# Transformer stack on eight cores: first halves of two head groups ahead of their second halves, and the first tokens' cross-attention queries inside the self-attention

### Which function is being tuned?

```python
def _mha(q_in, k_in, v_in, Wq, Wk, Wv, bv, causal):
    q = jnp.einsum('bsd,hde->bhse', q_in, Wq)
    k = jnp.einsum('btd,hde->bhte', k_in, Wk)
    v = jnp.einsum('btd,hde->bhte', v_in, Wv) + bv[None, :, None, :]
    scale = HEAD ** (-0.5)
    scores = jnp.einsum('bhse,bhte->bhst', q, k) * scale
    if causal:
        mask = jnp.tril(jnp.ones((S, T), dtype=bool))
        scores = jnp.where(mask, scores, -jnp.inf)
    p = jax.nn.softmax(scores, axis=-1)
    ...
x = input_tensor
sa = _mha(x, x, x, Wq1, Wk1, Wv1, bv1, causal=True)
x = _layernorm(sa + input_tensor, g1, be1)
ca = _mha(x, encoder_output, encoder_output, Wq2, Wk2, Wv2, bv2, causal=False)
x = _layernorm(x + ca, g2, be2)
ffn = jax.nn.relu(x @ Wf1 + bf1) @ Wf2 + bf2
x = _layernorm(x + ffn, g3, be3)
...
x = x + _L0_xattn_ref(_layernorm(x, axis=-1), ctx_1024, ...)   # the block above
x = x + _L0_ffn_ref(_layernorm(x, axis=-1), ...)               # linear + low rank
x = x + _L1_xattn_ref(_layernorm(x, axis=-1), ctx_1024, ctx_1024, ...)
x = x + _L1_ffn_ref(_layernorm(x, axis=-1), ...)               # gated experts
return x
```

### What does the change do?

The self-attention goes through eight phases, pairs of group and half: (0,0), (0,1), (1,0), (1,1), (2,0), (3,0), (2,1), (3,1). Chunk 0's norm, transposes and cross queries move from group 3's second half into phase (2,1); its pack (store, load) and its eight xmax operations with the transpose of their result (xneg) move into phase (3,1), and its buffers move to places that are free by then. Maxima are spread anew; the statistics semaphores follow the new order. The DMA queue's program is written out in the order of the phases; the load of wf2 now comes behind those of the low-rank matrices. The time keys of the late plan are set anew, and some WARM counts are cut. No arithmetic is changed. The diff, cut:

```diff
--- before.py
+++ after.py
...
-LAST_MAX_AT, NEG_AT, PV_LAG, OUT_AT, STEP_WEIGHT, ROW_WEIGHT, EARLY_MAXIMA = 6, 9, 3, 3, 600, 100, 8
-EVAC_AT, HALF_OUT_AT, CONTEXT_AT, CONTEXT2_AT, NORM_AT, TURN_AT, QUERY_AT, QUERY_PARTS_AT, MASKS_AT = 18, 21, 2, 1, 28, 42, 45, 45, 1
+LAST_MAX_AT, NEG_AT, PV_LAG, EVAC_AT, OUT_AT, STEP_WEIGHT, ROW_WEIGHT, EARLY_MAXIMA = 6, 9, 3, 2, 5, 600, 100, 8
+CONTEXT_AT, CONTEXT2_AT, NORM_AT, TURN_AT, QUERY_AT, QUERY_PARTS_AT, MASKS_AT, XMAX_AT, XNEG_AT = 2, 1, 6, 19, 21, 23, 2, 9, 25
+
+
+
+PHASES = [(0, 0), (0, 1), (1, 0), (1, 1), (2, 0), (3, 0), (2, 1), (3, 1)]
+PHASE_STEPS = [(n, tt, half) for n, half in PHASES for tt, c in STEPS if c == half]
+PHASE_UNITS = [(n, tt, c, j) for n, tt, c in PHASE_STEPS for j in range(GRP)]
+PHASE_FIRST = {phase: min(u for u, (n, _, c, _) in enumerate(PHASE_UNITS) if (n, c) == phase) for phase in PHASES}
+
+DIAGONAL = [(n, tt) for n, tt, c in PHASE_STEPS if c == tt // 4]
...
 def maxima_places():
     places = {}
-    units = len(STEPS) * GRP
-    steps_work = [STEP_WEIGHT + 512 * (c + 1) - max(P * tt, 512 * c) for tt, c in STEPS for _ in range(GRP)]
+    unit_work = [STEP_WEIGHT + 512 * (c + 1) - max(P * tt, 512 * c) for _, tt, c, _ in PHASE_UNITS]
+    rest = half_order(0, 1)[EARLY_MAXIMA:]
     for u in range(LAST_MAX_AT):
-        rest = half_order(0, 1)[EARLY_MAXIMA:]
-        places[(0, u)] = rest[len(rest) * u // LAST_MAX_AT:len(rest) * (u + 1) // LAST_MAX_AT]
-    for m in range(1, GROUPS):
-        maxima = half_order(m, 0) + half_order(m, 1)
-        window = [(m - 1, u) for u in range(LAST_MAX_AT, units)] + [(m, u) for u in range(LAST_MAX_AT)]
+        places[u] = rest[len(rest) * u // LAST_MAX_AT:len(rest) * (u + 1) // LAST_MAX_AT]
+
+    windows = [(LAST_MAX_AT, PHASE_FIRST[(1, 0)] + LAST_MAX_AT, [(1, 0), (1, 1)], [(1, 0)]),
+               (PHASE_FIRST[(1, 0)] + LAST_MAX_AT, PHASE_FIRST[(2, 1)] + LAST_OF_ALL, [(2, 0), (3, 0), (2, 1), (3, 1)],
+                [(2, 0), (3, 0), (2, 1)])]
+    for first, last, halves, turned in windows:
+        maxima = [at for m, half in halves for at in half_order(m, half)]
+        ends = {2 * TPB * (k + 1) + 3: phase for k, phase in enumerate(halves) if phase in turned}
         work = [ROW_WEIGHT + P * (st + 1) for _, _, _, st in maxima]
         done, passed = 0, 0
-        total = sum(steps_work[u] for _, u in window)
-        for n, u in window:
-            passed += steps_work[u]
+        total = sum(unit_work[first:last])
+        for u in range(first, last):
+            passed += unit_work[u]
             while done < len(maxima) and sum(work[:done + 1]) * total <= passed * sum(work):
-                places.setdefault((n, u), []).append(maxima[done])
+                places.setdefault(u, []).append(maxima[done])
                 done += 1
-                if done == len(maxima) // 2 + 3:
-                    places[(n, u)].append(("neg", m, 0))
+                if done in ends:
+                    places[u].append(("neg",) + ends[done])
         assert done == len(maxima)
     return places
+
+
+LAST_OF_ALL = 22
...
-    for n in range(GROUPS):
-        for u in range(len(STEPS) * GRP):
-            if u == NEG_AT:
-                yield "neg", n, 1
-            tt, c = STEPS[u // GRP]
-            yield "score", n, tt, c, u % GRP
-            if n == 0 and u in (1, 3):
-                yield "project", 0, EARLY_STEPS + 2 + u // 2
-            if u == 1 and n > 0:
-                yield "evach", n - 1, 1
-            if u == OUT_AT and n > 0:
-                yield "outh", n - 1, 1
-            if u == EVAC_AT:
-                yield "evach", n, 0
-            if u == HALF_OUT_AT:
-                yield "outh", n, 0
-
-            if n == 0 and CONTEXT_AT <= u < CONTEXT_AT + 10:
-                yield from context_plan(u - CONTEXT_AT)
-            if n == 1 and CONTEXT2_AT <= u < CONTEXT2_AT + 10:
-                yield from second_context_plan(u - CONTEXT2_AT)
-            if n == GROUPS - 1:
-                if NORM_AT <= u < NORM_AT + NORM_PIECES:
-                    yield "norm", 0, u - NORM_AT
-                if u == TURN_AT:
-                    yield "turn", 0
-                if u in (QUERY_AT, QUERY_AT + 2):
-                    yield "xq", 0, (u - QUERY_AT) // 2
-                if u in (QUERY_PARTS_AT, QUERY_PARTS_AT + 2):
-                    yield "xqm", 0, (u - QUERY_PARTS_AT) // 2
-                if u == MASKS_AT:
-                    yield "masks", 0
-            yield from places.get((n, u), [])
-            if u % GRP == PV_LAG and u > GRP:
-                yield ("pv", n) + STEPS[u // GRP - 1]
-        yield ("pv", n) + STEPS[-1]
+    for k, (n, tt, c, j) in enumerate(PHASE_UNITS):
+        phase = PHASES.index((n, c))
+        u = k - PHASE_FIRST[(n, c)]
+        if k in (NEG_AT, PHASE_FIRST[(1, 0)] + NEG_AT):
+            yield "neg", n, 1
+        if k == PHASE_FIRST[(2, 1)] + LAST_OF_ALL + 2:
+            yield "neg", 3, 1
+        yield "score", n, tt, c, j
+        if (n, c) == (0, 0) and u in (1, 3):
+            yield "project", 0, EARLY_STEPS + 2 + u // 2
+        if u == EVAC_AT and phase > 0:
+            yield "evach", *PHASES[phase - 1]
+        if u == OUT_AT and phase > 0:
+            yield "outh", *PHASES[phase - 1]
+        if (n, c) == (0, 0) and CONTEXT_AT <= u < CONTEXT_AT + 10:
+            yield from context_plan(u - CONTEXT_AT)
+        if (n, c) == (1, 0) and CONTEXT2_AT <= u < CONTEXT2_AT + 10:
+            yield from second_context_plan(u - CONTEXT2_AT)
+        if (n, c) == (2, 1):
+            for piece in range(NORM_PIECES):
+                if u == NORM_AT + 3 * piece // 2:
+                    yield "norm", 0, piece
+            if u == TURN_AT:
+                yield "turn", 0
+            if u in (QUERY_AT, QUERY_AT + 2):
+                yield "xq", 0, (u - QUERY_AT) // 2
+            if u in (QUERY_PARTS_AT, QUERY_PARTS_AT + 2):
+                yield "xqm", 0, (u - QUERY_PARTS_AT) // 2
+        if (n, c) == (3, 1):
+            if u == MASKS_AT:
+                yield "masks", 0
+            if XMAX_AT <= u < XMAX_AT + 16 and (u - XMAX_AT) % 2 == 0:
+                m = (u - XMAX_AT) // 2
+                yield "xmax", 0, m % 4, m // 4
+            if u == XNEG_AT:
+                yield "xneg", 0
+        yield from places.get(k, [])
+        if k % GRP == PV_LAG and k > GRP:
+            yield ("pv",) + PHASE_STEPS[k // GRP - 1]
+    yield ("pv",) + PHASE_STEPS[-1]
...
-SHIFTS = {("cross", 0): -5.7, ("cross", 1): -4.9, ("entry", 0): -60.9, ("entry", 1): -10.6, ("experts", 0): -32.0,
-         ("ffn", 0): 0.8, ("ffn", 1): -3.0, ("gating", 0): 8.1, ("gating", 1): 13.6, ("hides", 0): 61.3, ("loads", 0): 15.2,
...
+SHIFTS = {("cross", 0): -13.5, ("cross", 1): 9.2, ("entry", 0): -60.9, ("entry", 1): 7.4, ("experts", 0): -15.0,
+         ("ffn", 0): -15.4, ("ffn", 1): 1.1, ("gating", 0): 13.6, ("gating", 1): 30.8, ("hides", 0): 53.3, ("loads", 0): 14.2,
...
-        for name, stage in (("entry", cross_entry(c, 0)), ("maxima", cross_maxima(c, maxima[c])), ("cross", cross_heads(c, cross[c], firsts)),
+        for name, stage in (("entry", cross_entry(c, 0)), ("maxima", cross_maxima(c, maxima[c]) if c > 0 else ()), ("cross", cross_heads(c, cross[c], firsts)),
...
 WARM = {("max", 0, 0, 0): 14,
-        ("outh", 3, 1): 3, ("xmax", 0, 0, 0): 38, ("xmax", 0, 0, 1): 15, ("xq", 1, 0): 3, ("xscore", 1, 0): 5, ("xscore", 1, 2): 1,
-        ("xscore", 2, 0): 1, ("xscore", 2, 2): 1, ("xscore", 3, 0): 1, ("xscore", 3, 1): 1, ("xmax", 1, 0, 0): 28, ("xmax", 1, 0, 1): 7,
-        ("ffn_in", 4): 13, ("t_lin", 0): 31, ("yq", 0, 0): 3, ("t_lin", 4): 28, ("max2", 0, 0, 0): 60, ("max2", 1, 0, 0): 12, ("yq", 1, 0): 3,
+        ("outh", 3, 1): 3, ("xq", 1, 0): 3, ("xscore", 1, 0): 5, ("xscore", 1, 2): 1,
+        ("xscore", 2, 0): 1, ("xscore", 2, 2): 1, ("xscore", 3, 0): 1, ("xscore", 3, 1): 1, ("xmax", 1, 0, 0): 10, ("xmax", 1, 0, 1): 7,
+        ("ffn_in", 4): 13, ("t_lin", 0): 10, ("yq", 0, 0): 3, ("t_lin", 4): 12, ("max2", 0, 0, 0): 20, ("max2", 1, 0, 0): 12, ("yq", 1, 0): 3,
         ("score2", 0, 0): 17, ("pv2", 3): 2, ("out2", 3): 2, ("score2", 4, 0): 19, ("turn_n1", 0, 1): 7, ("product", 1, 0): 10,
         ("turn_n1", 1, 0): 8, ("turn_qk", 2): 18, ("logits", 1): 3, ("product", 5, 0): 10,
         ("t_in", 0): 34, ("t_in", 1): 2, ("t_in", 2): 2, ("t_in", 3): 2, ("t_in", 4): 3, ("neg", 0, 0): 4, ("max", 0, 0, 7): 2,
-        ("max", 3, 3, 6): 5,
-        ("xscore", 0, 0): 6, ("xneg", 1): 2, ("xpv", 2): 2, ("xpv", 3): 2, ("rank", 2): 2,
+        ("xscore", 0, 0): 3, ("xneg", 1): 2, ("xpv", 2): 2, ("xpv", 3): 2, ("rank", 2): 2,
         ("s1", 0): 6, ("p1", 1): 9, ("at", 1): 3, ("t_n2", TILES): 15, ("m1", 0): 5}
-WARM |= {("xmax", c, i, hh): 1 for c in range(CHUNKS) for hh in range(2) for i in range(1, 4)}
+WARM |= {("xmax", 1, i, hh): 1 for hh in range(2) for i in range(1, 4)}
...
-                 for pair in ((4096, 10240), (0, 6144))]
```

(141 more changed lines are left out.)

41 lines of the change are left out of this document (23 added, 18 removed).

### What did one profiled run look like?

The page is one execution under the profiler, slowest core; times in us unless marked ns, Lnnn a source line. Parts: engine busy times, 40 slices in busy tenths (PEclk is TensorE's granted clock), DMA queues, the critical chain, the costliest instruction groups (busy, mean ns, idle before and its releaser), DMA issues.

```text
span 586.7 us, 8968 instructions; the slowest of 8 cores (579.9 to 586.7 us)
## 1 busy us (share of the span) xinstructions
PE 528.7 (90%) x3192; PEld 305.8 (52%) x3192; DVE 360.8 (61%) x802; ACT 234.3 (40%) x514; POOL 182.5 (31%) x273
## 2 busy tenths in 40 slices
PE   7899879889897998989989999969899998998998
PEld 3345533433332334433569594544436666685788
DVE  4287758677775556327475758363556797874365
ACT  3430247567665740613862615024355022003172
POOL 4920241322223315040481702190023008207110
PEclk9889989999999798999999999999999999999999
DMA  7457731050110044370000001945304300002000
GB/s 204 91 141 202 199 108 35 1 161 30 28 15 2 1 104 59 104 144 22 1 1 2 1 1 30 277 70 116 51 5 161 127 0 1 1 1 73 0 1 19
DMA packets 31514, 37.98 MB, mean 65 GB/s; under 512 B 10458, under 2 KB 27888, under 8 KB 30832
## 3 DMA queue, kind: packets, MB, share of 16 engines
q1 hardware_dynamic: 30992, 34.25, 24.2%
q0 software_dynamic: 288, 3.15, 1.8%
q10 hardware_dynamic: 192, 0.02, 0.0%
HBM read 30.33 MB, written 6.79 MB: 63 GB/s over the span
## 4 chain that ended last, share of the span: by engine, by line
PE 53%; DVE 23%; DMA 8%; issue 5%; SPq 4%; ACT 4%; POOL 2%; DVEq 0%; ACTq 0%; POOLq 0%
PE PS L896 49%; DMA BC<-in_bcast 3%; DVE negm L2196 3%; DMA qk_parts<-ARENA 2%; DVE ARENA L2431 2%; DVE H L1946 2%; DVE H L1963 1%; DVE stats L1936 1%; DVE H L1954 1%; DVE ARENA L2263 1%; SPq L1495 1%; ACT ARENA L1715 1%; DMA ARENA<-xq_parts 1%; PE PS L1086 1%; DMA xq_parts<-ARENA 1%
## 5 line engine op out<-in xcount | busy, mean ns | idle before, releaser
L896 PE MATMUL PS<-ARENA 128*17 128x512 f32 (+13 forms) x840 | 137.7, 435 | 18.4 <-DVE negm L2196 8.3
L896 PE MATMUL PS<-zeros 128*128 128x512 bf16 x498 | 122.4, 389 | 10.4 <-DVE ARENA L2263 3.3
L1715 ACT ACTIVATE ARENA<-PS 128x512 f32<-128x512 f32 (+3 forms) x192 | 85.0, 494 | 63.2 <-PE PS L896 56.9
L2196 DVE TENSOR_REDUCE negm<-PS 128x1 f32<-128x128 f32 (+7 forms) x128 | 90.5, 751 | 26.9 <-PE PS L896 25.9
L896 PEld LDWEIGHTS PS<-ARENA 128*17 128x17 f32 (+4 forms) x840 | 40.8, 98 | 87.8 <-issue 41.4
L896 PEld LDWEIGHTS PS<-zeros 128*128 128x128 bf16 x498 | 48.1, 100 | 71.1 <-issue 14.4
L2547 POOL TENSOR_SCALAR_AFFINE_SELECT ARENA<-ARENA 128x128 f32<-128x128 f32 x128 | 37.3, 300 | 133.0 <-ACT ARENA L1715 131.4
L2520 POOL TENSOR_TENSOR rstd<-var,halves 128x4 f32<-128x4 f32 (+1 forms) x17 | 18.0, 1060 | 155.1 <-DVE var L1941 85.0
L896 PE MATMUL PS<-WQKVP,TRR 128*128 128x512 f32 x144 | 45.7, 398 | 1.1 <-DVE ARENA L2431 1.1
L1627 ACT ACTIVATE H<-X,lean,rstd 128x256 f32<-128x256 f32 x32 | 16.7, 592 | 57.4 <-DVE lean L1931 57.4
L896 PE MATMUL PS<-ARENA,W 77*17 77x512 f32 (+2 forms) x152 | 33.9, 457 | 1.6 <-ACT ARENA L1790 1.0
(11 more groups left out here) (281 smaller groups left out, 859.1 us busy)
## 6 DMA issues: line engine op xcount, KB each, us to landing
ARENA<-in_w SPq DMA_DIRECT2D x2, 2048.0 KB, 12.1
ARENA<-qk_parts SPq DMA_DIRECT2D x16, 192.0 KB
ARENA<-in_wqkv POOLq DMA_DIRECT2D x2, 1536.0 KB, 13.2
ARENA<-qk_parts SPq DMA_DIRECT2D x16, 128.0 KB
ARENA<-in_wf SPq DMA_DIRECT2D x2, 1024.0 KB, 10.8
BC<-in_bcast SPq DMA_DIRECT2D x1, 1792.0 KB, 19.1
qk_parts<-ARENA SPq DMA_DIRECT2D x2, 768.0 KB, 10.4
xq_parts<-ARENA SPq DMA_DIRECT2D x4, 384.0 KB, 4.2
```

Source lines behind the costliest of these rows:

```text
L896: return nc.tensor.matmul(o, lhsT, rhs, start=start, stop=stop, **kw)
L1715: ins = nc.scalar.activation(PROB[GRP * (step % 2) + j][:, 0:w], PS[:, uses[key][0], 0:w], ACT.Exp, scale=HD ** -0.5)
L2196: ins = v.tensor_reduce(negm[:, n % 2, at_column:at_column + 1], PS[:, bank:bank + 2, :].rearrange("p b s -> p (b s)")[:, 0:P * (st + 1)], ...
```

### How fast was the old version?

| | |
|---|---|
| median time (range of runs) | 592.59 us (591.82 to 607.6) |
| profiled execution, its own time | 588.78 us |
| its span on the slowest core | 586.7 us (cores 579.9 to 586.7) |
| PE (TensorE matmul) busy | 528.7 us (90%) |
| of it filler matmuls (PS<-zeros), 498 | 122.4 us |
| DVE (VectorE) busy | 360.8 us (61%) |
| ACT (ScalarE) busy | 234.3 us (40%) |
| POOL (GpSimd) busy | 182.5 us (31%) |
| chain that ended last | PE 53%, DVE 23%, DMA 8%, issue 5%, SPq 4%, ACT 4% |
| granted TensorE clock, by core | 0.975 to 0.990 |

### What was expected?

TensorE, fullest in the self-attention's last stretch, and behind it waits of the chain covered by filler were taken to set the time; -8.5 - 6.2 - 4 - 8 + 8, about -19 us, gave 574 us, range 562 to 588.

### Did it help?

Run time went up by 6.9%.

| | before | after |
|---|---|---|
| median time (range) | 593.4 us (591.82 to 607.6) | 633.39 us (628.68 to 637.39) |
| ratio to before, 95% interval | | 1.069 (1.055 to 1.083) |
| profiled execution, its own time | 588.78 us | 628.68 us |
| span of the slowest core | 586.7 us | 626.9 us |
| PE busy | 528.7 us | 521.9 us |

The change made the kernel 6.9% slower; 574 us were forecast. In some executions, whatever the kernel, the cores of one die show a lower granted clock than the others and end some per cent later, so ratios given with an interval leave these out, and beside the times stands the "faster die": the median span of the four cores of the die that ended first in an execution, and of these the median over the executions (625.2 us after the change, 583.7 in the profile of before).

A forecast was written before the change was run, and what follows sets the result against it.

The forecast's parts named there:

- The 14.7 us of filler and idle at the head go.: Behind the self-attention: chunk 0's round trip and maxima move under group 3's second half, so 8.5 us and 6.2 us go.
- Chunk 0 is ahead, and its work fills chunk 1's waits: 4 us; the later waits shrink: 8 us.: Chunk 0's work takes 4 of 8.3 us at 250.64; cut fillers at 369.86 and t_lin, half counted, give 8 us.
- The self-attention grows by 8 us.: Eight maxima (3.6 us) join TensorE, already 88% full; late rows of group 3's second half stall some 4 us.
- The 4 us for the late rows of group 3's second half: In the DMA queue these rows stand behind the store of the queries, which can stall their first score some 4 us.
- Late rows or a falling clock could make it 600 us.: Fixed TensorE order stalls on late rows or maxima, less filler lowers the clock: 600 us; over 2% slower given 0.05.

### Why was the prediction wrong?

The forecast was 19 us faster; the kernel became 40 us slower. The main cause is the new order of the operations behind the self-attention. With the old time keys and the old tail fillers put back, and the packed load moved ahead in the DMA queue, the kernel took 600.4 us, 1.010 times the time before; with the new keys and the same queue it took 628.0 us, 1.046 times. That is 3.5% of the time, about 21 us (25 us by the faster die, that is the median core of the die that ended first: 617.0 against 592.0 us). It is the order and not the number of fillers: with fillers put into every long wait of the changed kernel, 431 of them in the tail (from chunk 1's first transposes behind the self-attention to the end), that tail still took 369.0 us on core 1 (375.2 without them), and with the old order and 356 fillers 352.2 (349.0 before). A second cause, the late packed load inside the self-attention, is worth 4 to 8 us. A third runs through all of it: TensorE's clock fell in the new waits, and its 2,694 working matmuls took 429.0 us on core 1 instead of 402.9. Filling the waits gave back 13.5 us on the faster die (625.2 to 611.7); this share overlaps with the other two and does not add to them.

**"The 14.7 us of filler and idle at the head go."** This step failed. The filler is gone, but it was a measure of how long TensorE waited, not of what the path could save. Chunk 0's first cross scores started only 5.4 us earlier on core 0 (235.21 instead of 240.61 us), because the self-attention in front of them ended 25 us later. And chunk 1, whose chain comes last to the end, got its first transposes 18 to 20 us later. Moving chunk 0's maxima inside did pay: taken out again, chunk 1's transposes came 4.7 us later and the faster die ended 6.5 us later. It paid 5 to 6, not 15. The size of the term was misread too, by a little: the second wait counted in it, from 227.20 us on, was taken as 4.19 us of filler from a view that ended inside it. The whole stretch has 15 fillers:

```profile
227.20 5.10 PE L896 MATMUL PS<-zeros 128*128 128x512 bf16 x15 [1.97 <-DVE ARENA L2263]
```

**"Chunk 0 is ahead, and its work fills chunk 1's waits: 4 us; the later waits shrink: 8 us."** This is the step that failed most, and not where it looked. The two waits that were meant did shrink: that for chunk 1's packed queries from 6.1 us to 2.3 on core 1, with chunk 0's feed-forward beside it, and that ahead of the second cross maxima from 14.4 us of filler and idle to 4.2. Yet filler and idle time of the whole tail grew from 108.2 to 127.5 us, because other waits grew by more; those ahead of the norms' transposes alone grew from 20.4 to 35.7 us. The lead of one chunk helps only if its matmuls are in TensorE's order at the moment when the other waits. In two places the new order does the reverse. In the first, chunk 0's third norm and chunk 1's second stand piece by piece behind one another on VectorE. These are some of VectorE's instructions on the slowest core; L2079 opens chunk 1's norm, L2185 belongs to chunk 0's:

```profile
322.44 1.66 DVE L1961 SCALAR_TENSOR_TENSOR H<-H,rstd,BC 128x256 f32<-128x256 f32 x4
324.01 1.22 DVE L2079 TENSOR_TENSOR H<-H,ARENA 128x1024 f32<-128x1024 f32 x1
325.27 1.43 DVE L2185 TENSOR_TENSOR X<-X,H 128x256 f32<-128x256 f32 x4
...
332.50 1.67 DVE L1968 SCALAR_TENSOR_TENSOR H<-H,rstd,BC 128x256 f32<-128x256 f32 x4
```

Nothing but 13 fillers stands ahead of the transposes that wait for them, so TensorE is idle for 8.96 us, up to 333.12 us. In the second, up to 390.27 us, there is one chunk's chain only (VectorE from 379.38 us on, GpSimd, ScalarE), and 12 fillers are all that TensorE has in its order meanwhile: it is idle for 9.31 us. Before, in the 30 us up to 336, one chunk's feed-forward ran under the other's norm:

```profile
306.00:336.00 30.00, 29.55 (x177) 23.20 (x175) 18.21 (x39) 12.30 (x22) 13.70 (x12) 1.00 0.01 1
```

TensorE has 29.55 of 30 us busy there (6.87 of them filler), and 17.73 of 30 (7.82 of them filler) in the stretch from 315 to 345 us after the change, with VectorE at much the same (18.21 and 16.86). With the old keys filler and idle time ahead of the norms' transposes fell from 34.7 to 19.9 us on core 0, and the tail from 370.5 to 348.4: two thirds of the gain stand there. That the neighbouring norms are what does it is read from the traces; no run moved them alone. I had read the diff's smaller filler counts as a sign that the waits would shrink. They are only numbers that somebody wrote; the sorted order was there to be read, and I did not read which operations stood next to one another.

**"The self-attention grows by 8 us."** The term was there but mis-sized: it grew by 25.1 us on core 1, and chunk 1's transposes moved by 20.0. Moving the packed load ahead took 7 us off; the old keys took 2; taking the eight maxima out took 5.2 (I had 3.6); the phases themselves are the other 11, of which 4 us are matmuls at a lower clock and 7 us are filler and idle time. The 4 us for the late rows of group 3's second half were taken from no row; the wait for them measured 2.05 us. I had not asked whether the packed operands of group 3 would be there for maxima that now come a group earlier: their load stood in the queue behind rows that are written only at 116 us.

**"Late rows or a falling clock could make it 600 us."** The mechanism was right in kind, given 5%, and far too small. In the self-attention the clock fell from 1.00 to 0.87 on core 0 (from 120 us to its end), and fillers in the new waits brought chunk 1's transposes 3.8 to 4.7 us forward. In the tail the same fillers shortened it by 1.8 us on core 0 and 6.2 on core 1. The row that shows the fall is the nearly empty window from 385 to 391 us, with a granted clock of 0.50, that is the level of 1.2 GHz. The Trainium skill, "TensorE: Matmul & The Clock Gate", section "HAM oscillation — how this bites in real kernels", says that waits between bursts of matmuls put the clock back to half, so that the next burst starts slow. The trace agrees: the eight transposes behind that wait took 2.13 us, and eight of the same shape at 351.93 us before, at full clock, 1.19. What it costs, though, depends on the path: with the fillers cut from the kernel before and its order left alone, its clock fell from 0.98 to 0.95, and the time did not rise (ratio 0.988, 0.977 to 1.000).

What stays open: which moves of the new order cost how much, since all keys were put back at once; and how the third of the loss that goes with the clock divides between the new order and the new phases.

### What carries over to other kernels?

Filler and idle time ahead of an operation tell how long its engine waits, not what is won by moving the wait: ask which chain comes last, and whether the move starts that chain earlier. Where engines take a fixed order, a lead of one half over the other is worth only what the order puts into the other's waits, so read, from the order itself, what each engine has next while its partner is full; two norms side by side on VectorE left TensorE empty. A wait that shrinks can come back elsewhere, so judge an order by the sum of filler and idle time and not by the waits that it was made for. When operations are pulled forward, follow each of their operands back through the DMA queue: a load that used to have a group's time to spare stood behind a late write and cost 6 us of waiting.

### What did the hardware show that was not expected?

TensorE's mean clock can fall by 3% with no loss of time that the runs show: 162 fillers fewer in the kernel before made its working matmuls 17.7 us longer on core 1, and the die that ended first took 584.5 us instead of 585.7. The same effect is not free where waits stand among dense work: filling the waits of the changed kernel gave 13.5 us back, and a wait of 6.07 us in its self-attention left the 20 us around it at a clock of 0.83, with TensorE busy for 13.62 us of them instead of 18.15.
